# Moving the decay exponents and products by parity of the half, and the group scale from VectorE to ScalarE

**Profile.** How to read it: one execution, slowest core, us unless ns; L and a number is a source line. 1 busy time by engine, 2 the same in 40 slices (tenths; PEclk the granted TensorE clock), 3 DMA queues, 4 the chain that set the end, 5 groups by cost and what they waited for, 6 DMA issues and landing times.

```text
span 533.1 us, 8699 instructions; the slowest of 8 cores (524.2 to 533.1 us)
## 1 busy us (share of the span) xinstructions
PE 485.4 (91%) x3235; PEld 395.3 (74%) x3235; DVE 357.6 (67%) x662; ACT 322.4 (60%) x552; POOL 310.0 (58%) x157
## 2 busy tenths in 40 slices
PE   7949879899979967999999999999999999997993
PEld 7838765677756866998878887988888887645871
DVE  2869943324354579788997888878868878844444
ACT  1202120445355568999898888788787886634443
POOL 0737670445555407699998897779677974820000
PEclk9979989999999997999999999999999999999999
DMA  7675965398979426565567675875677653492000
GB/s 208 172 196 180 301 195 170 123 258 243 302 250 306 179 86 201 168 205 178 149 208 242 242 223 177 276 254 170 213 243 258 175 200 136 159 316 79 2 2 20
DMA packets 32842, 102.20 MB, mean 192 GB/s; under 512 B 3712, under 2 KB 3968, under 8 KB 32768
## 3 DMA queue, kind: packets, MB, share of 16 engines
q1 hardware_dynamic: 21504, 75.75, 43.2%
q10 hardware_dynamic: 11296, 25.89, 16.9%
HBM read 101.27 MB, written 0.26 MB: 190 GB/s over the span
## 4 chain that ended last, share of the span: by engine, by line
PE 55%; DVE 18%; DMA 13%; ACT 7%; issue 3%; POOL 2%; ACTq 0%; SPq 0%; POOLq 0%; DVEq 0%
PE bank L81 9%; PE bank L83 9%; PE bank L82 9%; PE bank L1235 8%; DMA stream<-w_D 7%; PE bank L1215 5%; DMA raw_ring<-w_A 5%; PE bank L1053 3%; PE bank L1211 3%; PE bank L1201 3%; DVE gate_silu_and_y L475 2%; PE bank L1130 2%; DVE w_hi L424 2%; DVE hid_lo L429 2%; ACT stream L803 2%
## 5 line engine op out<-in xcount | busy, mean ns | idle before, releaser
L360 POOL TENSOR_TENSOR w_lo<-raw_ring,w_hi 128x1024 fp32r<-128x1024 f32 (+1 forms) x97 | 237.9, 2467 | 148.7 <-DVE w_hi L424 93.2
L81 PE MATMUL bank<-x_turned_hi,w_hi 128*128 128x256 f32 x436 | 127.4, 292 | 4.4 <-DVE x_turned_lo L436 4.1
L82 PE MATMUL bank<-x_turned_lo,w_hi 128*128 128x256 f32 x436 | 123.9, 284 | 0.0
L83 PE MATMUL bank<-x_turned_hi,w_lo 128*128 128x256 f32 x436 | 123.7, 284 | 0.0
L590 DVE SCALAR_TENSOR_TENSOR x_conv_and_silu<-bank,par,x_conv_and_silu 128x255 f32<-128x255 f32 (+2 forms) x192 | 77.5, 471 | 23.5 <-ACT x_conv_and_silu L878 23.5
L81 PEld LDWEIGHTS bank<-x_turned_hi,w_hi 128*128 128x128 f32 x436 | 84.2, 193 | 10.3 <-DVE x_turned_lo L436 4.6
L82 PEld LDWEIGHTS bank<-x_turned_lo,w_hi 128*128 128x128 f32 x436 | 84.2, 193 | 1.3 <-issue 0.2
L83 PEld LDWEIGHTS bank<-x_turned_hi,w_lo 128*128 128x128 f32 x436 | 84.0, 193 | 0.0
L780 ACT ACTIVATE w_hi<-raw_ring 128x1024 fp32r<-128x1024 f32 x60 | 61.3, 1049 | 3.4 <-DMA raw_ring<-w_x 3.4
L1235 PE MATMUL bank<-whole_ring,y_turned 128*128 128x512 f32 x128 | 57.3, 593 | 0.0
L540 DVE SCALAR_TENSOR_TENSOR ternary<-stream,thr,above 128x1024 fp8e4<-128x1024 f32 x24 | 34.4, 1437 | 24.7 <-ACT above L815 24.7
(11 more groups left out here) (166 smaller groups left out, 935.7 us busy)
## 6 DMA issues: line engine op xcount, KB each, us to landing
stream<-w_D ACTq DMA_DIRECT2D x48, 512.0 KB, 5.9
raw_ring<-w_x SPq DMA_DIRECT2D x32, 512.0 KB, 4.7
raw_ring<-w_gate SPq DMA_DIRECT2D x32, 512.0 KB, 6.2
whole_ring<-w_out SPq DMA_DIRECT2D x32, 512.0 KB, 5.8
raw_ring<-w_B SPq DMA_DIRECT2D x17, 512.0 KB, 6.6
raw_ring<-w_A SPq DMA_DIRECT2D x15, 512.0 KB, 5.1
whole_ring<-w_bc SPq DMA_DIRECT2D x8, 512.0 KB, 5.8
whole_ring<-w_fuse SPq DMA_DIRECT2D x4, 512.0 KB, 7.2
```

The lines of the kernel that those rows point to most:

```text
L81: pe.matmul(out, lh, rh, start=start, stop=False)
L82: pe.matmul(out, lh, rl, start=False, stop=False)
L83: return pe.matmul(out, ll, rh, start=False, stop=stop)
L360: g.tensor_tensor(split_tile(w_lo, *n), wtile(*n), f32(split_tile(w_hi, *n)), ALU.subtract)\
```

**Starting point.**

| what | us |
| --- | --- |
| time, median of 3 runs (533.12 to 540.14) | 536.1 |
| time of the profiled execution | 535.02 |
| its span on the slowest core | 533.1 |
| span of the 8 cores | 524.2 to 533.1 |
| TensorE busy / VectorE / ScalarE / GpSimd | 485.4 / 357.6 / 322.4 / 310.0 |
| TensorE busy from 300 to 333 (two halves) | 33.00 |
| table load of ScalarE, one | 1.28 |
| exponents of one half, two activations | 0.63 and 0.61 |
| group scale on VectorE, one (128x1024), median place / last | 1.76 / 0.75 |
| decay product on VectorE, 128x1024 | 1.21 to 2.33 |
| decay differences, four / three token products, VectorE | 1.11 / 3 x 0.68 |

**Computes.**

```python
dt = jnp.clip(jax.nn.softplus(dt + dt_bias), DT_MIN, DT_MAX)
cs = jnp.cumsum(dA, axis=-1)
seg = cs[..., :, None] - cs[..., None, :]
Lmat = jnp.where(tri, jnp.exp(seg), 0.0)          # the decays
scores = jnp.einsum('bclhn,bcshn->bchls', Cc, Bc) * Lmat
Ydiag = jnp.einsum('bchls,bcshp->bclhp', scores, xdt)
...
Y = (Ydiag + Yoff).reshape(Bsz, S, H, P) + x * D[None, None, :, None]
...
yg = y * jax.nn.silu(gate)
yg_g = yg.reshape(Bsz, S, NG, GROUP)
rstd = jax.lax.rsqrt(jnp.mean(jnp.square(yg_g), axis=-1, keepdims=True) + EPS)
out = (yg_g * rstd).reshape(Bsz, S, INTER) * norm_w
return out @ out_proj_w.T
```

**Modification.** In steps with odd q, ScalarE takes the exponents of half q-1 (an even half) behind the gate's silu; in even q they stay ahead of the taps and silus. VectorE multiplies the decays of even halves one step later, in step j+2 behind the first convolution; those of odd halves keep their place. The group scale is an activation on ScalarE in place of a tensor_scalar on VectorE.

```diff
 # VectorE
-            def group_scale(g):
-                s = g % 2
-                v.wait_ge(S.grstd_done, g + 1)
-                v.tensor_scalar(yg[:, s, :], yg[:, s, :], grstd[:, s:s + 1], None, ALU.mult).then_inc(S.yn_done, 1)
...
                 if q < HALVES:
                     x_conv(q, 0)
+                if q >= 2 and q % 2 == 0:
+                    decays(q - 2)
...
                 if 2 <= q <= HALVES:
                     y_of(q - 2)
-                if 1 <= q <= HALVES:
+                if q >= 2 and q % 2 == 0:
                     decays(q - 1)
...
                     for i in quant_beside(q):
                         quantise(i)
-                if q % 2 == 0 and q >= 4:
-                    group_scale((q - 4) // 2)
...
-            group_scale(GROUPS - 1)
             y_turned(GROUPS - 1)
 # ScalarE
+            def group_scale(g):
+                s = g % 2
+                a.wait_ge(S.grstd_done, g + 1)
+                a.activation(yg[:, s, :], yg[:, s, :], ACT.Copy, scale=grstd[:, s:s + 1]).then_inc(S.yn_done, 1)
...
                     if q < HALVES:
                         falls(q - 1)
-                    decay_exp(q - 1)
+                    if q % 2 == 0:
+                        decay_exp(q - 1)
...
                 if 1 <= q <= HALVES:
                     gate_silu(q - 1)
+                if q % 2:
+                    decay_exp(q - 1)
+                elif q >= 4:
+                    group_scale((q - 4) // 2)
...
             squares(HALVES - 1)
+            group_scale(GROUPS - 1)
```

**After the run.** Run time went up by 8.9%.

| | us |
| --- | --- |
| before, median of 4 runs (533.12 to 540.14) | 536.89 |
| after, median of 4 runs (582.09 to 589.16) | 585.52 |
| ratio of after to before | 1.0893, 95% interval 1.0793 to 1.0993 |
| profiled execution after; its span on the slowest core | 588.5; 586.6 |
| span of the 8 cores after | 563.4 to 586.6 |

The change costs 49 us.

A forecast was written before the change was run, and what follows sets the result against it. The prediction took TensorE to bound the Mamba stage. Its terms, 4 + 5 + 2.5 - 3 = +8.5 us, were put at +7 because queues usually take up a part: 543 us, range 535 to 551.

The forecast's parts named there:

- The limit: Mamba stage: TensorE busy 33.00 of 33.00 us from 300 to 333, so relief of ScalarE and VectorE was credited only 3 us.
- The chain: Gate's silu to per-head products: start at about 321.6 to 322.7 against 321.10, about 0.8 us in each of five even halves.
- The step that failed: TensorE's new waits in even halves: 0.8 us in each of five, some 2.5 in halves 2 and 4, 2 to 3 in 16.
- The product's duration: VectorE, behind the next half's convolution: the late decay product was taken to last 1.2 to 2.3 us.
- The halves 2, 4 and 16: In 2 and 4 output products are missing and TensorE arrives earlier, some 2.5 us lost each; in 16 a 2 to 3 shift.
- The group scale: VectorE: 8 scalings of 1.76 us removed, counted with the saved table loads in a credit of 3 us.
- The rival: About 532 us if earlier signs hide the late product and few TensorE gaps around 200 to 262 and 450 close; no separate chance.

**Why the prediction was wrong.**

The main cause of the 49 us: VectorE's decay product of the eight even halves came too late for TensorE, which waited for it 16.8 us in all on the slowest core, and there ran at half clock for about 7 us behind each such wait in the middle of the stage. With the rest of the change kept and only this product moved to the end of the odd step, into time that VectorE had to spare, the kernel took 548.3 us; with the product left late but TensorE's wait filled with repeated matmuls it took 562.8, against 585.5 with the full change. So about 37 us hang on the product's place, and about 23 of the 49 on the clock. The forecast was 543 us, in a range of 535 to 551.

- **The limit, right.** The forecast said that TensorE sets the pace, so that the saved table loads and scalings buy nearly nothing. 14 table loads of 1.28 us fell away (about 16 were forecast), ScalarE's busy time fell by 9.7 us and VectorE's by 8.5, and the time rose.
- **The chain, right.** The forecast put the exponents of an even half behind the gate's silu and followed the silu, the exponents, the sign, the ternary operation, the decay differences, the token products, the convolution and the late product to TensorE's per-head products. The trace shows this chain: from the start of the gate's silu to the start of the per-head products it measured 13.55 us (372.40 to 385.95), where the forecast's terms add up to 12.1 to 13.2, and 11.6 before. Its two late links, exponents and product, depend on each other: late product and scale without late exponents 556.5 us (three waits), late exponents and scale without late product 548.3 (none for the product), all together 585.5 (eight waits). The parts alone cost 1.4%, 2.4% and 2.8%, together 8.9%.
- **The step that failed: a wait was priced at its own length.** The forecast put 0.8 us on each even half from 6 to 14 and 2.5 on halves 2, 4 and 16. Its sum was 4 + 5 + 2.5 - 3 = 8.5, less 1.5 that queues were to take up, for which no run shows anything. The trace shows a wait of 1.76 us in a middle half, and then TensorE at 0.50 of its clock from 346 to 353: the per-head products took 2.87 us for 1.89, and the gate's twelve matmuls 5.2 us for 2.8. That makes 1.8 + 1.0 + 2.4 = 5.2 us for each even half, over six times the forecast. The interval from one even half to the next says the same: 35.74 us before, 40.95 after. For the five even halves 6 to 14 that is 26 us in place of 4. The trace of the kernel before had a hint: from 200 to 217 us on its slowest core, a stretch with a wait of 3.5 us, TensorE's clock stood at 0.80. The Trainium skill, page "TensorE: Matmul & The Clock Gate", section "HAM oscillation — how this bites in real kernels", describes a kernel that waits once for every tile, some 3 to 5 us, and starts each tile at the lower clock. By that rule the loss returns with every even half; on six cores of eight the trace agrees, with a shorter wait, while on cores 3 and 7 the clock stayed at 1.00 from 300 to 464 us behind the same waits of 1.76 us. Those two were the fastest, 563.4 and 565.6 us, about where the filled wait put the whole kernel (562.8).
- **The product's duration, too small.** The forecast took 1.2 to 2.3 us. In its new place, beside GpSimd's low parts, it took 2.84 to 3.14. That is the missing 1 us of wait (1.76 against 0.8). An estimate from the same rows: with 1.21 us in that place the wait of a middle half would have been 1.76 - (2.92 - 1.21) = 0.05 us, almost nothing. By this estimate the wait needed both, the late place and GpSimd's hold.
- **The halves 2, 4 and 16, too small.** The forecast put 2.5 us on each, one wait of 2 to 3 in half 16. There TensorE waited twice: 3.38 us ahead of the product with the carried state and again 2.78 us ahead of the per-head products. The first of the two came about because the late exponents delay the decay differences too, not the product alone. From the per-head products of half 14 to those of half 16 it was 27.9 us before and 37.75 after on core 5.
- **The group scale, wrong side.** The forecast credited its move as relief of VectorE. The kernel before with the scale alone moved was 1.37% slower (interval 0.23 to 2.52). ScalarE waits in order for GpSimd's factor, 1.61 us, ahead of work that TensorE needs, and TensorE then waited 2.4 us in step 5 on the slowest core (1.1 before) and lost its clock once. A part of the 1.37% may be a lower clock on two cores, 0.93 from 300 to 460 us, whose cause was not found. In company of the late exponents it cost nothing more.
- **The rival, that it ends at about 532 us.** It would have needed signs that come earlier. They came later: 2.97 us behind the gate's silu, in place of 0.49.

What stays open: why the clock stays up on two cores behind the same wait. It is no property of the cores: over the five executions of the changed kernel on record, one to four of the eight cores had a mean granted clock of 0.947 or more and the others 0.936 or less, and which ones changed from one execution to the next. Nor does the length of a wait decide alone, as in the kernel before a wait of 2.18 us on core 5 at 244.5 us left the clock at 1.00. Open too is why in the kernel with the scale alone two cores ran at 0.93 with TensorE busy nearly all the time.

**What to carry to other kernels.**

Where TensorE is the limit, look for the margin of every operand it takes, in the stage with the shortest bridge, before work is moved later on a helper engine; table loads saved on an engine with time to spare are worth nothing against a margin of one microsecond. Price a new wait of TensorE with the clock behind it: here 1.8 us of waiting cost 5.2 where the clock fell, and 2.0 where it did not. And place a VectorE operation with two inputs from SBUF in a pause of GpSimd: 1.2 us or 2.9 for the same work.

**What the runs showed of the hardware that was not expected.**

- A wait of 1.76 us after a stretch of dense work was enough to halve TensorE's clock for about 7 us on six cores; the same wait did not do so on two, nor did one of 2.18 us in the kernel before. Matmuls that repeat a result kept it at 1.00 from 300 to 464 us and made the kernel 23 us faster, though they add 13.8 us of TensorE's work (16 of 0.86 us).
- In the kernel with the filled wait all eight cores ran at a granted clock of 1.00 for 164 us at a stretch, with TensorE busy for 163.8 of them.
- A VectorE product of two SBUF tiles, 1.21 us when undisturbed, ended 1.1 us behind the end of GpSimd's tile when it was issued beside one, in all eight even halves, as if it had not begun before.
